# Four graph layers on one core: pieces of the edge matrix inside a turn, kernel products one by one, tables and norms in parts

## The chip, the core and the metric

One core of a Trainium2 chip runs one program. The time is that of one execution in device microseconds (us); the median of three runs stands for a kernel. The engines are TensorE (PE in the profile, PEld for its weight loads), VectorE (DVE), ScalarE (ACT), GpSimd (POOL), which issues the gathers, and SyncE (SP), which issues loads and stores. Each has its own instruction queue and waits on semaphores that others count up.

## The reference

A graph of 12500 nodes with 32 features; 212500 edges (src, dst), sorted by dst; each edge has 3 attributes. Four layers, each `x = layernorm(x + layer(x))`:

```python
h  = relu(gin(x, W1, b1, W2, b2)); x0 = gin(h, W3, b3, W4, b4)
   # gin: agg = segment_sum(x[src], dst); relu((agg + x) @ Wa + ba) @ Wb + bb
x1 = twice segment_sum(relu(x)[src] * dinv[src] * dinv[dst], dst)
x2 = three times bn(leaky(sconv(x)) + x)     # the third without leaky
   # sconv: sum over 8 corners of basis * (x @ W[64 kernels])[src], mean over dst, + x @ R + b
x3 = mean over 4 heads of segment_sum(att * hp[dst], src)   # att: softmax over the edges of a src
```

## The kernel before, in words

Edges are cut into 1664 tiles of 128, 16 tiles make a half (104 halves), 4 tiles a sub. Of two ways that the program holds, chosen at run time in `two_ways` (L434), the data take the one called close. `hold` (L489) is a wait with a count for the waiter's own progress. A `Signal` is a semaphore with a plan of its events for each pass.

**Linear passes** (gin1, gin2, gcn1, gcn2). A part of the edges is summed from gathered rows: GpSimd issues 16 indirect DMAs for each half (L740), TensorE multiplies each tile with its one-hot matrix (L827), VectorE adds the windows of 12 nodes into the accumulator (L1645). The other part goes through a dense edge matrix of counts. In gin1, the first pass (13 turns of 8 steps and 24 groups, `near_gin1`, L857 and L1660), that matrix is also made: VectorE codes one-hots (L1653, L1657), TensorE builds counts (L839), ScalarE evicts them (L1211) and stores them to DRAM (L1215). A unit is 32 windows; its matrix comes back in 9 pieces on ScalarE's queue (L1195, two buffers), TensorE multiplies each (L854, 11 matmuls) into one PSUM bank, and VectorE adds the 32 windows (L1709). Before the change unit i-1 is multiplied in turn i, one piece at the end of each of its 8 steps and the ninth at the last, and its 32 windows are added at the turn's end; the last unit follows behind the last turn. ScalarE begins each step with a piece's load and then waits for the step's basis (made by VectorE, L1517 to L1525, from edge attributes that SP loads) to store it (L1204); SP loads attributes and indices (L561) in one queue.

**Spline passes** (`moments`, L907 and L1760). The basis of two attributes times a one-hot of the window is made for two tiles at a time (L1778), rows are weighed with the third attribute's basis (L1567, `weight_rows`), TensorE multiplies both for each tile (L933) into one of four PSUM banks, and VectorE adds the 16 moments of 12 nodes (L1789) into one of two buffers of moments. When a half is full, 16 products with the kernels (L919, `times_kernels`), four behind each of tiles 5, 7, 9 and 11 of the next half, make its aggregate, which VectorE adds (L1797) ahead of that half's tile 15; ScalarE then clears the buffer (L1248, 2.28 us). SP loads the indices of a half (L586) when its ring slot's earlier gathers have landed, and the basis (L597) when VectorE has made the products of the half before. VectorE waits for all 16 gathers of a half ahead of its first rows.

**Node phases** (`node_phase`) run 14 blocks of 7 node tiles through the weights; the table that the next pass gathers from is stored whole once all of it is made. `layer_norm` is seven operations over 128x3136, after the node phase.

**Collecting and attention.** One gather pass brings rows and scores (L740 with tab_att) for five chunks of edges. Behind each chunk `attention_chunk` makes the weights (on VectorE, with TensorE's turns and ScalarE's exponentials) and `half_sums` sums the weighed rows: a one-hot by comparison of a row of places with the nodes (L1861, both in SBUF), the weighing with four heads (L1867), four heads' products (L953) and an add (L1855). SP loads the rows of half sums back between index loads (`collect_in_chunks`). After the fifth chunk come the final node phase (L1064, L1494), the residual add (L2148), the norm and the output store.

Of the kernel before, what the change touches and what calls it, by code (L numbers as in the profile page):

```python
# [26 lines left out]
ALU = mybir.AluOpType  # L27
# [3 lines left out]
P = 128  # L31
# [31 lines left out]
STEPS = 8  # L63
SPLIT1 = 3 * C + 1
# [11 lines left out]
SEAM = 8  # L76
HEADS = 4
# [48 lines left out]
def build(nc, x, src_tile, dst_tile, dst_base, half_base, src_row, dst_ext, attr_tile, gW1, gb1, gW2, gb2, gW3, gb3,  # L126
          gW4, gb4, sW, sR, sb_, sg, sbe, aw, fc_w, fc_b, abias, out):
    ctx = ExitStack()
    with ctx:
# [55 lines left out]
        def piece(p, r):  # L185
# [10 lines left out]
        weights = nodes[:, seg_at + (SCAL + HEADS) * MOST:seg_at + (SCAL + 2 * HEADS) * MOST]\  # L196
            .rearrange("p (c t) -> p c t", c=HEADS)
        seg_at += (SCAL + 2 * HEADS) * MOST
# [25 lines left out]
        mom = carve(2 * K12 * (GW + TW)).rearrange("p (h k n) -> p h k n", h=2, k=K12)  # L224
        vb = carve(SUB * K12 * TW).rearrange("p (s k j) -> p s k j", s=SUB, k=K12)
# [9 lines left out]
        after_row = carve(MOST)  # L235

# [90 lines left out]
        near_basis = ps[:, 7, 0:2 * G * KS].rearrange("p (h t k) -> p h t k", h=2, k=KS)  # L327

# [21 lines left out]
        mom_zero = Signal(sem("mom_zero"), {p: halves + 2 for p in SPLINE}, wide={})  # L350
# [28 lines left out]
        gathered = {p: [sem(f"got_{p}{r}") for r in range(RING)] for p in TABLE}  # L379
# [78 lines left out]

        def piece_uses(p, r):
# [12 lines left out]
        def sums_bank(p, s):  # L472

            return 6 if p == "gin1" else 6 + s % 2

# [61 lines left out]
        def _(sp):  # L537
# [5 lines left out]
            def store_table(p):  # L543
# [3 lines left out]
                sp.wait_ge(table_ready, n)  # L547
                sp.dma_start(TABLE[p].rearrange("(t p) c -> p t c", p=P), src).then_inc(stored, 16)

            def index_loads(p, close=True):  # L550
# [4 lines left out]
                if near and p == "gin1":  # L555
# [8 lines left out]
                    def turn_(i, ahead):  # L564
                        for o in range(STEPS):
                            k, h = STEPS * i + o, o % 2
                            if o < ahead:
                                load_idx(i, o + ring)
                            sp.wait_ge(bas_ready.sem, bas_ready.done(p, k - 2))
                            sp.dma_start(attr[:, h, :, :].rearrange("p t d -> p (t d)"),  # L570
                                         attr_tile[:, bass.ds(k * (G * 3), G * 3)]).then_inc(attr_in[h], 16)

                    for j in range(ring):
                        load_idx(0, j)
# [4 lines left out]
                with sp.Fori(0, turns) as i:  # L579
                    for j in range(hpt):  # L580
                        k, r, h = hpt * i + j, j % ring, j % 2
                        tile0 = k * G + first
                        use = (hpt // ring) * i + j // ring
                        if p != "apply":
                            sp.wait_ge(gathered[p][r], use * (16 * G))
# [40 lines left out]
            def collect_in_chunks():  # L626
# [19 lines left out]
                for q_ in range(q):  # L646
# [4 lines left out]
                    if late <= n // 2:  # L651
                        load_segments(q_ + 1)
                for j in range(chunk_halves(q)[1]):
                    load_rows(q, j)

            def rest(close):
# [20 lines left out]
                if not close:  # L677
                    sp.wait_ge(scal_copied.sem, scal_copied.done("collect", halves - 1))
                    for r in range(RING):
                        sp.wait_ge(rows_out[r], 16 * TURNS)  # L680
                    sp.wait_ge(table_ready, len(STORES) + 1)
                    index_loads("apply", close)
                sp.wait_ge(table_ready, len(STORES) + (1 if close else 2))
                full = NT - 1
                sp.dma_start(out[0:full * P, :].rearrange("(t p) c -> p t c", p=P),
                             xn[:, 0:full, :]).then_inc(out_stored, 16)
                sp.dma_start(out[full * P:N, :], xn[0:LAST_ROWS, full, :]).then_inc(out_stored, 16)
                sp.wait_ge(out_stored, 32)
# [5 lines left out]
        def _(pool):  # L694
# [14 lines left out]
            def gathers(p, close=True):  # L709
# [13 lines left out]
                if p != "gin1":  # L723
                    hold(pool, "pool", stored, 16 * (STORES.index(p) + 1))
                else:
                    hold(pool, "pool", ones_set, 1)
                with pool.Fori(0, turns) as i:
                    for j in range(hpt):
# [10 lines left out]
                        for t in range(G):  # L739
# [3 lines left out]
                            ).then_inc(gathered[p][r], 16)  # L743
# [9 lines left out]
        def _(pe):  # L753
# [103 lines left out]
            def near_gin1(p):  # L857
# [9 lines left out]
                def turn_(i, first=False):  # L867
                    for o in range(STEPS):
# [17 lines left out]
                for c in range(NCH):  # L886
                    dense(NEAR_TURNS[p] - 1, c)
# [19 lines left out]
            def moments(p):  # L907
# [4 lines left out]
                def times_kernels(k, h, part):  # L912

                    if part == 0:
                        hold(pe, "pe", mom_added.sem, mom_added.done(p, G * k - 1))
                        hold(pe, "pe", mom_zero.sem, mom_zero.done(p, k))
# [1282 lines left out]
```

## Time and profile before

| | us |
|---|---|
| median of 3 runs | 20319.13 (20294.94 to 20348.45) |
| the profiled execution | 20328.34, span 20326.5, mean granted clock 0.666 |
| first pass | 126 to 2822 |
| gin2, with its node phase | 2977 to 4948 |
| gcn1 and gcn2 | 4948 to 8055 |
| spline passes | 8137 to 11157, 11218 to 14333, 14402 to 17509 |
| collecting | 17612 to 20080, its last chunk to 20250 |
| final node phase, norm, store | 20250 to 20326.5 |

Busy over the span: TensorE 50%, VectorE 36%, ScalarE 9%, GpSimd 51%. Rows of groups give busy time, the mean of one in ns and the idle time ahead of them with what ended it; rows in order of time give start, length, engine and line.

### The profile page before, as it was taken

How to read it: one execution, taken by the hardware profiler on the slowest of the kernel's cores; microseconds unless marked ns; L12 is line 12 of the kernel's file. 1: busy time of each engine (PE TensorE's matmuls, PEld its weight loads, DVE VectorE, ACT ScalarE, POOL GpSimd, SP SyncE). 2: the span in 40 equal slices, each digit the busy share in tenths (PEclk: the TensorE clock that was granted, in tenths of full speed). 3: DMA queues.
4: the chain of work that ended last, by engine and by line, in shares of the span. 5: the costliest groups of instructions: out<-in, count | busy, mean ns of one | idle time of the engine just before them, and what ended most of it. 6: DMA issues, size and time to landing. Idle time of an engine off the chain costs nothing.

```text
span 20326.5 us, 218620 instructions
## 1 busy us (share of the span) xinstructions
PE 10255.4 (50%) x45542; PEld 6433.4 (32%) x45542; DVE 7250.2 (36%) x21322; ACT 1849.1 (9%) x1480; POOL 10323.2 (51%) x10674
## 2 busy tenths in 40 slices
PE   3444457775554554555555455555455555302224
PEld 1222222222333332434434333333334334202224
DVE  3333322222112112444444444444444444313437
ACT  3333320000000000000000000000000000000000
POOL 4444435554555554455554455555355555476773
PEclk6666667777767666666666666666666666556666
DMA  3444434443554554000000100000000000112111
GB/s 124 155 155 152 158 114 129 125 125 97 185 179 159 184 181 140 15 15 15 15 15 14 17 15 15 15 15 15 15 15 15 15 15 15 23 31 44 43 43 46
DMA packets 1184028, 1456.97 MB, mean 72 GB/s; under 512 B 415010, under 2 KB 627140, under 8 KB 1183173
## 3 DMA queue, kind: packets, MB, share of 16 engines
q10 hardware_dynamic: 565552, 1132.67, 16.0%
q0 software_dynamic: 338944, 197.81, 6.2%
q1 hardware_dynamic: 278678, 119.14, 2.6%
q14 instruction: 811, 6.64, 0.1%
q8 instruction: 43, 0.70, 0.0%
HBM read 1129.74 MB, written 319.05 MB: 71 GB/s over the span
## 4 chain that ended last, share of the span: by engine, by line
issue 15%; another core or an unknown queue 15%; PE 15%; DVE 9%; DVEq 4%; POOL 2%; ACT 0%; DMA 0%; SPq 0%; ACTq 0%; POOLq 0%
PE ps L933 10%; PE ps L919 4%; DVE work L1789 2%; POOL work L740 2%; DVE work L1778 1%; DVE work L1567 1%; DVEq L1805 1%; DVEq L1789 1%; DVEq L1793 1%; DVEq L491 1%; PE ps L953 1%; DVE nodes L1922 1%; DVEq L1806 1%; DVEq L492 0%
## 5 line engine op out<-in xcount | busy, mean ns | idle before, releaser
L740 POOL DMA_INDIRECT work<-tab_sp,idx x4992 | 4712.3, 944 | 4824.1 <-DMA idx<-in_src_tile 2973.2
L933 PE MATMUL ps<-work 128*128 128x192 f32 x9984 | 3418.0, 488 | 3813.8 <-DVE work L1789 1991.0
L933 PEld LDWEIGHTS ps<-work 128*128 128x128 f32 x9984 | 2382.0, 276 | 4769.0 <-DVE work L1789 2850.3
L1789 DVE TENSOR_TENSOR work<-work,ps 128x192 f32 x4992 | 1761.0, 353 | 4883.7 <-remote 2913.3
L740 POOL DMA_INDIRECT work<-tab_gcn,idx x1664 | 1587.1, 954 | 1340.2 <-PE ps L827 765.0
L740 POOL DMA_INDIRECT work<-tab_att,idx x1664 | 1771.9, 1065 | 848.1 <-issue 518.2
L854 PE MATMUL ps<-nodes,work 128*96 128x384 bf16 (+1 forms) x6664 | 1956.5, 418 | 413.3 <-issue 216.2
L919 PE MATMUL ps<-work,wk 128*32 128x144 f32 x10080 | 1979.0, 356 | 7.5 <-DVE work L1789 6.9
L740 POOL DMA_INDIRECT work<-in_x,idx x1248 | 1206.4, 967 | 1493.8 <-PE ps L827 1086.1
L1645 DVE TENSOR_TENSOR big<-big,ps 32x12 f32 (+2 forms) x3936 | 619.5, 157 | 3491.6 <-remote 1329.3
L839 PE MATMUL ps<-nodes 128*128 128x396 bf16 x2496 | 798.6, 465 | 1365.0 <-ACT nodes L1211 614.9
L1248 ACT ACTIVATE work<-zero 128x2496 f32<-128x2496 f32 x318 | 725.4, 2282 | 8339.4 <-remote 5584.5
L919 PEld LDWEIGHTS ps<-work,wk 128*32 128x32 f32 x10080 | 1250.7, 135 | 678.8 <-issue 415.6
L827 PE MATMUL ps<-work 128*32 128x12 f32 (+2 forms) x7872 | 573.7, 202 | 1705.7 <-DVE big L1645 1056.4
L740 POOL DMA_INDIRECT work<-tab_h,idx x1024 | 983.6, 960 | 836.7 <-PE ps L827 500.6
L1778 DVE TENSOR_TENSOR work<-work,ps 128x384 f32<-128x384 f32 x2496 | 1368.5, 548 | 7.9 <-issue 4.6
L854 PEld LDWEIGHTS ps<-nodes,work 128*96 128x96 bf16 (+1 forms) x6664 | 903.9, 142 | 1166.2 <-issue 855.8
L827 PEld LDWEIGHTS ps<-work 128*32 128x32 f32 (+2 forms) x7872 | 488.9, 140 | 2062.0 <-DVE big L1645 1214.9
L1709 DVE TENSOR_TENSOR big<-big,ps 96x12 f32 (+3 forms) x3360 | 551.9, 164 | 1645.1 <-issue 1189.8
L1211 ACT ACTIVATE nodes<-ps 128x1188 bf16<-128x1188 f32 x832 | 929.4, 1160 | 1718.5 <-remote 676.4
L953 PE MATMUL ps<-work 128*128 128x144 f32 x3584 | 537.7, 313 | 618.9 <-DVE work L1867 288.5
L1567 DVE TENSOR_TENSOR work<-work,ps 128x512 f32<-128x512 f32 x1248 | 849.6, 681 | 0.9 <-DVE ps L1771 0.5
(225 smaller groups left out, 5725.1 us busy)
## 6 DMA issues: line engine op xcount, KB each, us to landing
nodes<-counts_d ACTq DMA_DIRECT2D x468, 1056.0 KB
counts_d<-nodes ACTq DMA_DIRECT2D x104, 2376.0 KB
nodes<-counts_d ACTq DMA_DIRECT2D x144, 1320.0 KB
work<-counts_d ACTq DMA_DIRECT2D x117, 1056.0 KB
work<-tab_sp,idx POOLq DMA_INDIRECT x4992
work<-basis_d SPq DMA_DIRECT2D x312, 160.0 KB, 2.2
work<-edge_rows SPq DMA_DIRECT2D x112, 320.0 KB
edge_rows<-work ACTq DMA_DIRECT2D x104, 320.0 KB
```

What stands on the lines that cost most here:

```text
L740: pool.indirect_dma_start(out=rows(p, r)[:, t, 0:ROW[p]], out_offset=None, in_=TABLE[p], in_offset=bass.IndirectOffsetOnAxis(ap=idx[:, r, ...
L827: last = nc.tensor.matmul(ps[0:m, bank, q * LW:(q + 1) * LW], row(q), oh_near(p)[:, h, s * SUB + q, :], start=True, stop=True)
L839: last = nc.tensor.matmul(ps[:, 3 * (b % 2) + q, 0:w], lo_oh[:, (b // SUB) % 2, b % SUB, :], code_oh[:, b % 4, q * w:(q + 1) * w], start=T ...
L854: last = nc.tensor.matmul(to, part[:, t, 0:m], got, start=(t == 0), stop=(t == NT - 1))
L919: last = nc.tensor.matmul(ps[0:C, 4 + h, 0:GW], wk[:, l, kk, :], mom[:, 1 - h, kk, 0:GW], start=(kk == 0), stop=(kk == K12 - 1))
L933: nc.tensor.matmul(ps[:, t % SUB, 0:K12 * TW], u0[:, s % 2, t % SUB, :], vb[:, t % SUB, :, :].rearrange("p k j -> p (k j)"), start=True, s ...
L953: last = nc.tensor.matmul(ps[:, 4 + h, 0:GW], weighed[:, s, t % SUB, :], near_half[:, h, t, :], start=(t == 0), stop=(t == G - 1))
L1211: nc.scalar.activation(out_[:, :, :, b, :], ps[:, 3 * (b % 2):3 * (b % 2) + 3, 0:CODES // 3] .rearrange("p q (m w) -> p q m w", w=LW), ACT ...
L1248: return nc.scalar.activation(mom[:, h, :, :], zero[:, :].unsqueeze(2).broadcast_to([P, K12, GW + TW]), ACT.Copy)
L1567: v.tensor_tensor(u0[:, s % 2, :, :].rearrange("p t (a c) -> p t a c", c=C), rows(p, r)[:, t0:t0 + SUB, 0:C].unsqueeze(2).broadcast_to([P, ...
L1778: v.tensor_tensor(vb[:, t % SUB:t % SUB + 2, :, :], bs[:, h, t:t + 2, KS:].unsqueeze(3).broadcast_to([P, 2, K12, TW]), oh_close[:, h, t:t ...
L1789: v.tensor_tensor(to, to, got, ALU.add).then_inc(mom_added.sem, 1)
```

## The change

Five parts. (1) First pass: the pieces of unit i are multiplied in turn i, at groups 4, 6, 8, 11, 13, 15, 18, 20 and 23 of its 24 (in turn 0 at groups 15 to 23), and the unit's windows are added eight at a time behind groups 0 to 3 of the next turn. A piece's load is issued behind the eviction that goes with its product two pieces earlier. The basis's wait and store go behind the fifth eviction of a step, and the attribute loads from SP's queue to ScalarE's. (2) Spline passes: kernel products one by one, two behind each of tiles 3 to 6 and one behind each of tiles 7 to 14; four buffers of moments; the aggregate is added after tile 15; landings are counted by four tiles. (3) Tables are signalled and stored in two halves. (4) The norm's subtraction of the mean is one operation with the scaling of the sum; in gin2 the residual add and the centring are done block by block. (5) Collecting: blocks of nodes whose edges are done go through the final weights, the norm and the table behind each chunk (`whole_blocks`), and 77 of 98 tiles are stored ahead of the last chunk's; the attention weights and the row of places lie in PSUM.

```diff
+SLOTS = 3
+FIRST_DENSE = STEPS - 3
+WHOLE = (2, 5, 8, 11, BLOCKS)
...
+        def piece_at(o, x, first):
+            at = {SLOTS * FIRST_DENSE + c if first else 4 + 19 * c // (NCH - 1): c for c in range(NCH)}
+            return at.get(SLOTS * o + x)
...
@@ TensorE, near_gin1
-                        if not first:
-                            dense(i - 1, o)
-                            if o == STEPS - 1:
-                                dense(i - 1, NCH - 1)
+                            if piece_at(o, x, first) is not None:
+                                dense(i, piece_at(o, x, first))
...
-                for c in range(NCH):
-                    dense(NEAR_TURNS[p] - 1, c)
...
@@ VectorE, near_gin1
-                    if not first:
-                        add_dense(i - 1, SUB * (SUBS * hpt * i + SUBS * hpt))
+                            pos = SLOTS * o + x
+                            if not first and pos < UNIT[p] // OCT:
+                                add_dense(i - 1, [pos], SUB * (SUBS * hpt * i + (pos + 1)))
...
@@ ScalarE, store_counts
-                        if not first:
-                            load_piece(i - 1, o + 1)
-                        act.wait_ge(bas_ready.sem, bas_ready.done("gin1", k))
-                        act.dma_start(basis_d[...], bas[...]).then_inc(bas_out[h], 16)
                         for b in range(OCT):
+                            if b == SUB + 1:
+                                act.wait_ge(bas_ready.sem, bas_ready.done("gin1", k))
+                                act.dma_start(basis_d[...], bas[...]).then_inc(bas_out[h], 16)
+                                if not (last and o >= STEPS - 2):
+                                    act.dma_start(attr[...], attr_tile[...]).then_inc(attr_in[h], 16)
...
+                            c = piece_at(o, b // SLOTS, first) if b % SLOTS == SLOTS - 1 or b == OCT - 1 else None
+                            if c is not None and c + 2 < NCH:
+                                load_piece(i, c + 2)
+                            elif c is not None and not first and not last:
+                                load_piece(i + 1, NCH - 1 - c)
...
@@ TensorE, moments
-                            if t >= SUB and t % 2 == 1 and (t - SUB) // 2 < SUBS:
-                                times_kernels(k, h, (t - SUB) // 2)
+                            for _ in range(2 if SUB - 1 <= t < 2 * SUB - 1 else 1 if 2 * SUB - 1 <= t < G - 1 else 0):
+                                times_kernel(k, r, kernel)
+                                kernel += 1
...
+                pe.wait_ge(mom_zero.sem, mom_zero.done(p, RING - 1))
...
@@ VectorE, moments and weight_rows
+                        hold(dve, "dve", landed[r][s], rows_landed(p, turn + 1))
...
-                    hold(dve, "dve", gathered[p][r], (i + 1) * (16 * G))
...
-                            if t == G - 2:
-                                add_aggregate(k, h)
+                        add_aggregate(k, h)
...
@@ VectorE, norms
-                link(v.tensor_scalar(stat[:, :], stat[:, :], 1.0 / C, None, ALU.mult))
-                link(v.tensor_tensor(yn, yn, over_features(stat[:, :]), ALU.subtract))
+                link(v.scalar_tensor_tensor(y, over_features(stat[:, tiles], n), -1.0 / C, y, ALU.mult, ALU.add))
...
+                    if p in ("gin2", "apply"):
+                        dve.wait_ge(out_done.sem, out_done.done(p, b))
+                        link(v.tensor_tensor(yn[:, tiles, :], yn[:, tiles, :], xn[:, tiles, :], ALU.add))
+                        centre(tiles)
...
@@ SP, store_table
+                for half in range(2):
+                    tiles = slice(half * NT // 2, (half + 1) * NT // 2)
+                    sp.wait_ge(table_ready, 2 * n - 1 + half)
...
@@ collecting
+        weights = ps[:, 1:4, :].rearrange("p b n -> p (b n)")[:, 0:HEADS * MOST].rearrange("p (c t) -> p c t", c=HEADS)
+        places = ps[:, 7, 0:GW]
...
-                    v.tensor_tensor(near_half[:, h, :, :], iota_f[:, :].unsqueeze(1).broadcast_to([P, G, GW]),
+                    v.tensor_tensor(near_half[:, h, :, :], places.unsqueeze(1).broadcast_to([P, G, GW]),
...
                         half_sums("apply", q)
+                        whole_blocks(q)
...
-                node_phase("apply", close)
-                link(v.tensor_tensor(yn, yn, xn[:, :, :], ALU.add))
-                layer_norm()
-                table()
```

`whole_blocks` on VectorE takes a block's product from PSUM, adds the bias and the residual, centres and squares it (six operations of 224 columns); after the chunk's two or three blocks ScalarE takes the root, and two operations and the table's signal follow. On TensorE a block is 7 matmuls.

## Rows read from the trace of the kernel before

**Rows 1.** The page's part 5: line engine op out<-in xcount | busy, mean ns | idle before, releaser.

```profile
L740 POOL DMA_INDIRECT work<-tab_sp,idx x4992 | 4712.3, 944 | 4824.1 <-DMA idx<-in_src_tile 2973.2
...
L919 PE MATMUL ps<-work,wk 128*32 128x144 f32 x10080 | 1979.0, 356 | 7.5 <-DVE work L1789 6.9
```

**Rows 2.** Stages: start:end, us, busy PE PEld DVE ACT POOL (counts), clock, DMA share, GB/s.

```profile
126.00:2822.00 2696.00, 1213.38 (x6266) 574.28 (x6266) 1022.37 (x4030) 929.44 (x832) 1160.97 (x1200) 0.63 0.47 156
8137.00:11157.00 3020.00, 1760.45 (x6690) 1216.76 (x6690) 1268.53 (x3226) 241.79 (x106) 1526.04 (x1616) 0.68 0.08 15
17612.00:20080.00 2468.00, 517.66 (x3248) 475.22 (x3249) 875.36 (x1102) 81.11 (x164) 1771.93 (x1664) 0.59 0.20 43
20250.00:20327.00 77.00, 40.23 (x196) 40.10 (x195) 27.16 (x23) 0.38 (x1) 0.00 (x0) 0.51 0.19 22
```

**Rows 3.** One spline period in order of time: start, us, engine line, [idle before <-releaser].

```profile
9505.41 0.94 POOL L740 DMA_INDIRECT work<-tab_sp,idx  x1 [9.34 <-DMA idx<-in_src_tile]
...
9515.87 1.17 PE L919 MATMUL ps<-work,wk 128*32 128x144 f32 x8
...
9519.76 0.36 DVE L1789 TENSOR_TENSOR work<-work,ps 128x192 f32 x1 [3.84 <-remote]
...
9524.18 0.94 POOL L740 DMA_INDIRECT work<-tab_sp,idx  x1 [0.30 <-issue]
9528.24 0.85 DVE L1789 TENSOR_TENSOR work<-work,ps 128x192 f32 x2 [7.06 <-remote]
9528.39 2.28 ACT L1248 ACTIVATE work<-zero 128x2496 f32<-128x2496 f32 x1 [26.73 <-remote]
...
9534.49 0.94 POOL L740 DMA_INDIRECT work<-tab_sp,idx  x1 [9.37 <-DMA idx<-in_src_tile]
```

**Rows 4.** VectorE in order of time, the last two halves of the first spline pass.

```profile
11133.01 0.29 DVE L1797 TENSOR_TENSOR big<-big,ps 32x144 f32 x1 [0.33 <-issue]
...
11149.27 0.29 DVE L1797 TENSOR_TENSOR big<-big,ps 32x144 f32 x1 [0.54 <-issue]
```

**Rows 5.** The longest waits in the first pass, turns 2 to 11: us in total, times, longest.

```profile
POOL work L740 <- PE ps L827: 885.6, 61, 30.8
...
ACT nodes L1211 <- DVE bas L1525: 495.6, 45, 36.2
...
PE ps L839 <- ACT nodes L1211: 475.0, 168, 14.9
```

**Rows 6.** First pass: the adds at a turn's end, the tail's pieces, then gathers by stretch.

```profile
L1709 DVE TENSOR_TENSOR big<-big,ps 97x12 f32 x32 | 5.4, 168 | 23.9 <-issue 20.2 <-DVE big L1709 0.9
...
L854 PE MATMUL ps<-work 128*97 128x384 bf16 x97 | 24.1, 416 | 12.9 <-DMA work<-counts_d 12.9
...
685.00:735.00 50.00, 15.36 (x17) 0.65 0.35 118
766.00:798.00 32.00, 15.83 (x16) 0.65 0.51 166
2757.00:2823.00 66.00, 0.00 (x0) 0.72 0.50 174
```

**Rows 7.** Groups by line: the second node phase's norm, then the final node phase.

```profile
L1427 DVE TENSOR_TENSOR work<-nodes 128x3136 f32<-128x3136 f32 x1 | 3.4, 3426 | 0.0
...
L1064 PE MATMUL ps<-wh,big 128*128 128x32 f32 x196 | 40.5, 392 | 0.8 <-DVE big L1855 0.8
```

**Rows 8.** Collecting: GpSimd in order of time, gathers in a stretch, comparisons (L1861) in two.

```profile
18397.72 1.40 POOL L740 DMA_INDIRECT work<-tab_att,idx  x1 [29.27 <-DMA idx<-in_src_tile]
...
18405.22 2.33 POOL L740 DMA_INDIRECT work<-tab_att,idx  x1 [0.30 <-issue]
...
18393.00:18468.00 75.00, 58.09 (x41) 0.99 0.31 77
...
18393.00:18468.00 75.00, 36.01 (x15) 0.99 0.31 77
18498.00:18542.00 44.00, 0.00 (x0) 0.50 0.19 39
```

More of the change, by code:

```diff
@@ L378, in build @@
         basis_in = [sem("basis_in0"), sem("basis_in1")]
-        gathered = {p: [sem(f"got_{p}{r}") for r in range(RING)] for p in TABLE}
+        gathered = {p: [sem(f"got_{p}{r}") for r in range(RING)] for p in TABLE if p not in SPLINE}
+        landed = [[sem(f"landed{r}{s}") for s in range(SUBS)] for r in range(RING)]
         rows_in = [sem("rows_in0"), sem("rows_in1")]
@@ L723, in gathers @@
                 if p != "gin1":
-                    hold(pool, "pool", stored, 16 * (STORES.index(p) + 1))
+                    hold(pool, "pool", stored, 32 * (STORES.index(p) + 1))
                 else:
@@ L956, in half_sums, with whole_blocks @@
                                 last.then_inc(sums_ready.sem, 1)
+            def whole_blocks(q):
+                _, n, before = chunk_halves(q)
+                hold(pe, "pe", agg_added.sem, agg_added.done("apply", before + n - 1))
+                for b in range(WHOLE[q - 1] if q else 0, WHOLE[q]):
+                    hold(pe, "pe", out_done.sem, out_done.done("apply", b - 2))
+                    for j in range(BT):
+                        t = b * BT + j
+                        last = nc.tensor.matmul(ps[:, 4 + b % 2, j * C:(j + 1) * C], acc[:, t * P:(t + 1) * P], wh[:, :],
+                                                start=True, stop=True)
+                    last.then_inc(out_ps.sem, 1)
             def turn_rows(q):
@@ L1216, in turn_ @@
                                       staged_counts[:, h, :].rearrange("p (c n) -> p c n", c=NCH)).then_inc(counts_out[h], 16)
-                    load_piece(i, 0)
+                    if first:
+                        load_piece(1, 1)
+                        load_piece(1, 0)
                 turn_(0, first=True)
-                with act.Fori(1, NEAR_TURNS["gin1"]) as i:
+                with act.Fori(1, NEAR_TURNS["gin1"] - 1) as i:
                     turn_(i)
-                for c in range(1, NCH):
-                    load_piece(NEAR_TURNS["gin1"] - 1, c)
+                turn_(NEAR_TURNS["gin1"] - 1, last=True)
             def load_counts(p):
@@ L1481, in node_phase @@
                 if p in mom_zero.plan:
-                    dve.wait_ge(mom_zero.sem, mom_zero.done(p, halves + 1))
+                    dve.wait_ge(mom_zero.sem, mom_zero.done(p, halves + RING - 1))
                 for b in range(BLOCKS):
@@ L1594, in edge_pass @@
                         if p in SPLINE:
-                            hold(dve, "dve", gathered[p][r], (i + 1) * (16 * G))
+                            for s in range(SUBS):
+                                hold(dve, "dve", landed[r][s], rows_landed(p, i + 1))
                             hold(dve, "dve", basis_in[h], (2 * i + (r // 2 + 1)) * 16 + 16 * (HALVES // 2) * SPLINE.index(p))
@@ L1694, in near_gin1 @@
                 tl.close(NEAR_TURNS[p] - 1)
-                add_dense(NEAR_TURNS[p] - 1, added.events(p))
+                add_dense(NEAR_TURNS[p] - 1, list(range(UNIT[p] // OCT)), added.events(p))
             def add_unit(p, unit, sides, octs=None):
@@ L2003, in attention_chunk, with table, by_halves @@
                 v.tensor_tensor(dall, dall, seg, ALU.mult).then_inc(alpha_made, 1)
-            def table():
-                link(v.tensor_copy(stat[:, 0:1], epsc[:, :]))
-                dve.sem_inc(table_ready, 1)
+            def table(parts=1):
+                link(v.tensor_copy(colsum[:, 0:1], epsc[:, :]))
+                dve.sem_inc(table_ready, parts)
+            def by_halves(make):
+                for half in range(2):
+                    make(slice(half * NT // 2, (half + 1) * NT // 2))
+                    table()
             for r in range(RING):
```

203 lines of the change are left out of this document (128 added, 75 removed).

## The prediction

> **What bounds the kernel now.** I read the page's groups first, then the busy times by stage, then one period of each stage in order of time. The costliest group is the gathers of the three spline passes: 4992 indirect DMAs of 944 ns, 16 per half, with as much idle time ahead of them [rows 1]. By stage no engine is full: in the first spline pass (3020 us for 104 halves, so 29.0 us a half) TensorE is busy 58%, VectorE 42%, GpSimd 51%; the first pass and the collecting pass look the same, only that GpSimd is at 72% in the latter [rows 2]. So the times are set by waits, and these are read from one period [rows 3].
>
> There the reader is to see when results reach their waiters. GpSimd's burst of 16 gathers runs from 9505.41 to 9525.12, 19.7 us. TensorE works in order, and at 9515.87 it begins the four kernel products that stand behind tile 9 (t=9), so the products of tiles 7 and 8 are done by then; the add of tile 7 on VectorE starts only at 9519.76, and that of tile 8 at 9528.24: 12 us after its product, 3.1 us after the last gather's end. ScalarE's clear, which waits on something else, comes free 0.15 us later. The next burst starts at 9534.49, 29.1 us after the first, because its indices are loaded by SP behind a basis load that waits for VectorE's products. I read this as: while a burst runs, completions of TensorE reach the others late, whoever waits. The counter-check is the end of the pass, where no gather runs: two halves' results are added 16.3 us apart (11133.01 to 11149.27) instead of 29 [rows 4]. A period is thus burst (19.7) + hold (3.1) + the three tiles to t=11, the loads and the landing (6.3), and 12 us of it are not work.
>
> **The change, part by part.** All against the profiled execution's 20328.3 us (9 above the median of the three runs).
>
> *Kernel products spread.* 16 products take 1979.0/315 = 6.3 us per half [rows 1], and all stay; only their order changes: two behind each of tiles 3 to 6 and one behind each of tiles 7 to 14, so 8 stand ahead of tile 7 where 4 stood. In the stretch with prompt signals (from 9528 to about 9512 of the next period) VectorE passes t=8 to t=5; TensorE gets about as many products in it as before. If the hold is a matter of time, as rows 3 say, t=8 is still added 3 us after the burst, and the period stays. I take 0. Bounds: one tile more or fewer in the prompt stretch is 1268.5/104/16 = 0.76 us a half, times 312 halves 240 us to either side. Three more waits per half on VectorE and SP (four landing signals instead of one) and the later add of the aggregate lie in that bound; behind the waiting VectorE stand its own adds, for which TensorE waits, but the gathers land two halves ahead.
>
> *Four moment buffers.* At a pass's start TensorE now waits for four clears of 2.28 us [rows 3], where VectorE waited for two: two more are 4.6 us, three passes, with a little lag **+15** (0 to +18).
>
> *First pass.* GpSimd waits there for TensorE's sums (885.6 us), ScalarE for the basis (495.6 us) and TensorE for ScalarE's evictions (475.0 us) [rows 5]. At a turn's end 32 adds come in one block, with 5.4 us of work and 23.9 us idle ahead of them, and gathers thin out: 17 in the 50 us around it, 16 in 32 us of a stretch without it [rows 6], so some 17 us more, 12 times, 204 us. The adds go into the next turn's first four groups, eight at a time. There they cost between nothing (VectorE waits anyway) and all of it (29 us a turn); I take 12, which leaves 12 × 5 = **-60**. The tail has 66 us without a gather, in it nine pieces (97 matmuls, 24.1 us busy and 12.9 idle) and the last 32 adds; the pieces' 37 us and the adds of the unit before them go, about **-50** (-37 to -55). In turn 0 nine pieces are put into its last third, with loads two deep; in the tail they take 37 us, so **+40** (25 to 60). ScalarE's wait for the basis moves behind the fifth eviction, where it is long done. The rows don't say how much of TensorE's 475 us it causes; between nothing and a third I take half of that, **-80** (0 to -160). The attribute loads leave SP's queue, so SP's index loads no longer stand behind a basis wait; but the gathers wait for TensorE, not for indices, so nothing. On ScalarE they, and each piece's load, stand now behind the evictions: a load waits for that very piece's product, and the next eviction stands behind it; this may cost up to 1 us a piece, 9 × 12, +110. Together **-150**, from -450 to +110.
>
> *Node phases and layer norms.* In the second node phase the residual add and the centring (five passes of 3.4 us [rows 7]) go into the 14 blocks, which are spaced by TensorE and ScalarE at about 3 us with VectorE mostly idle: -15. Tables stored by halves let the first half leave earlier, ahead of gathers that wait for it, in seven places; no row prices that, between nothing and half a 3.4 us pass each, less a small instruction or two: -10. Together **-25** (-40 to +10).
>
> *The end.* The final node phase (196 matmuls, 40.5 us busy for 14 blocks [rows 7]), the add and the norm (22 us) and the store make up the last 77 us [rows 2]. Blocks of finished chunks are done earlier; three blocks (9 us), some small operations (4 us) and a store of a fifth remain, about 20 us, and chunk 3's blocks add 10 us to the chain after the last gather: **-47** (-60 to -20).
>
> *Collecting.* The attention weights and the row of places move from SBUF to PSUM. Where the half sums run now, every third gather takes 2.33 us instead of 0.94, in step with the 2.55 us comparison, which reads both inputs from SBUF; GpSimd also stands 29.3 us idle for its indices once, and such places come five or six times. But in that slow stretch the half sums go on at 5 us each (15 in 75 us), while beside gathers at full pace not one comparison starts in 44 us [rows 8]. By the Trainium skill's page "SBUF — State Buffer", section "SBUF: two separate sides", VectorE with two SBUF inputs shuts out a GpSimd operation that reads SBUF, and with an operand in PSUM it doesn't; the trace agrees in the direction (2.33 against 0.94), and the rule taken alone would give a gain here of the whole excess. By rows, 41 gathers beside 15 half sums take 58.1 us, 0.47 each over the 0.944 of [rows 1], so 1.3 us a half sum; some 80 of the 96 half sums of the first four chunks run so, -104. Against that the half sums lose the slow stretches in which they make headway. With signals held, a gathered half that has two half sums with it costs 19.7 + 3.1 + 2 × 5 = 33 us, against 75/41 × 16 = 29 now: 40 such halves, +160. The two together give +56; as GpSimd's idle places may fill a little, **+40** (-104 to +360).
>
> The sum: 0 + 15 - 150 - 25 - 47 + 40 = -167, so **20,161**.
>
> **Rivals.** *(1) Slower: full-pace gathers starve the half sums.* Place: the collecting pass, chunks 0 to 3. The row without a comparison in 44 us speaks for it; against it, that SP loads indices only after rows of the half sums, so GpSimd must pause. Price: if only one half sum gets through per burst, a gathered half with two costs a second hold, some 9 us, 40 times: +360 in place of +40, 20,480. It decides the sign from 5 us a half on. Its condition is that the gathers come to full pace once a comparison reads one input from PSUM. By the page just named they do. Chance 0.18.
>
> *(2) Much faster: the products hold the tiles.* If t=6 and t=8 come late because four products stand before each, 1.2 to 2.1 us a group, spreading takes some 2 to 3 us from every period: 312 × 2.5 = 780, so 19,380 (19,300 to 19,700 with other terms). For it: tiles 6 and 8 are the first behind a group. Against: TensorE had finished tile 8 some 12 us before its add. Chance 0.14.
>
> *(3) Nothing of the first pass is gained.* The adds only move, ScalarE's piece waits take the gain, and the tail alone remains: -167 + 150 - 50 + 40 gives 20,300. For it: in a stretch without the block of adds 16 gathers still take 32 us, so the adds bound few halves. Chance 0.16.
>
> **How the numbers follow.** The forecast has 0.52, with its own range 20,000 to 20,330. A measurement tells 0.3%, 61 us. Faster by more: 0.44 of the forecast, 0.14 of rival 2, 0.02 of rival 3, 0.60. Within: 0.08 and 0.10, 0.18. Slower: 0.18 of rival 1 and 0.04 of rival 3, where a tile is lost in the spline passes, 0.22. The range goes from 19,800 to 20,480: it leaves out most of rival 2 and the dearer half of rival 1.
>
> **What would show it.** Spline windows: 29.0 us a half, the add after t=8 still 3 us after the burst; a period of 27 or less means rival 2. First pass: turns some 12 us shorter, no 50 us for 17 gathers at their ends, and the 66 us after the last gather down to some 15. Collecting: gathers of 0.94 us beside comparisons, and either the pass's end within 60 us of now or, for rival 1, over 200 later. The last store 20 us after the last half sum. What would make me wrong above all is a changed period of the spline passes: each 0.1 us there is 31 us.

## The result, and where the time went

The changed kernel takes 20981.6 us (median of 8 runs, 20961.7 to 20995.1) against 20318.2 (8 runs): the ratio is 1.032, with an interval of 1.031 to 1.0336. It is slower by 3.2%, where 20,161 was forecast and 20,480 was the upper end. The profiled execution spans 20955.9 us, 629 more than the one of before. By first and last gathers of the passes that splits so:

| stretch | before | after | difference | forecast |
|---|---|---|---|---|
| start to the first gather of gin2 | 2957.4 | 2802.1 | -155 | -150 |
| gin2 with its node phase | 1979.0 | 1960.0 | -19 | -25 with the row below |
| gcn1 and gcn2 | 3117.5 | 3122.2 | +5 | |
| spline passes, to the first gather of collecting | 9576.7 | 10232.7 | +656 | +15 |
| collecting, first to last gather | 2448.9 | 2557.1 | +108 | +40 |
| behind the last gather | 247.2 | 281.8 | +35 | -47 |

The first row came as forecast; it is the sum of stretches that are taken apart below. The spline passes alone are as much as the whole loss. The busy times by stage of the kernel after, which answer to [rows 2] (first pass, first spline pass, collecting, behind its last gather; us, then busy us of PE, PEld, DVE, ACT and POOL with counts, clock, DMA share, GB/s):

```profile
126.00:2665.00 2539.00, 1141.70 (x6266) 553.46 (x6266) 1026.04 (x4007) 933.23 (x832) 1183.72 (x1200) 0.66 0.51 166
7965.00:11215.00 3250.00, 2158.62 (x6647) 1127.48 (x6647) 1296.70 (x3219) 243.85 (x107) 1530.77 (x1616) 0.64 0.08 14
18100.00:20674.00 2574.00, 515.11 (x2896) 465.88 (x2896) 823.30 (x1074) 86.67 (x173) 1642.05 (x1664) 0.57 0.19 40
20674.00:20956.00 282.00, 154.93 (x1112) 145.09 (x1112) 239.79 (x359) 10.21 (x19) 0.06 (x1) 0.78 0.18 43
```

In the spline pass the instructions are as many as before, and TensorE is busy 66% instead of 58%. The kernel products alone, as many as in [rows 1], take 1395.4 + 1370.3 = 2765.7 us of TensorE in place of 1979.0, so 8.8 us a half in place of 6.3:

```profile
L937 PE MATMUL ps<-nodes,wk 128*32 128x144 f32 x5088 | 1395.4, 395 | 2.7 <-DVE nodes L1881 2.7
L937 PE MATMUL ps<-work,wk 128*32 128x144 f32 x4992 | 1370.3, 394 | 0.0
```

One period of the pass in order of time, for [rows 3]:

```profile
9192.71 0.94 POOL L764 DMA_INDIRECT work<-tab_sp,idx  x1 [11.59 <-DMA idx<-in_src_tile]
...
9200.20 1.00 PE L952 MATMUL ps<-work 128*128 128x192 f32 x2 [2.80 <-issue]
...
9201.13 1.17 PE L937 MATMUL ps<-nodes,wk 128*32 128x144 f32 x4
...
9202.23 1.01 PE L952 MATMUL ps<-work 128*128 128x192 f32 x2
...
9203.17 1.17 PE L937 MATMUL ps<-nodes,wk 128*32 128x144 f32 x4
...
9204.27 1.01 PE L952 MATMUL ps<-work 128*128 128x192 f32 x2
...
9206.89 0.35 DVE L1881 TENSOR_TENSOR nodes<-nodes,ps 128x192 f32 x1 [2.47 <-issue]
...
9211.47 0.95 POOL L764 DMA_INDIRECT work<-tab_sp,idx  x1 [0.30 <-issue]
9215.55 0.85 DVE L1881 TENSOR_TENSOR nodes<-nodes,ps 128x192 f32 x2 [7.85 <-remote]
...
9218.93 1.01 PE L952 MATMUL ps<-work 128*128 128x192 f32 x2
...
9220.49 1.01 PE L952 MATMUL ps<-work 128*128 128x192 f32 x2
...
9221.85 0.33 SPq L607 DMA_DIRECT2D idx<-in_src_tile  x1
...
9224.57 0.95 POOL L764 DMA_INDIRECT work<-tab_sp,idx  x1 [12.15 <-DMA idx<-in_src_tile]
```

The burst is as long as before (9192.71 to 9212.42, 19.7 us), and so is the hold: the first add behind it starts 3.1 us after its end. But this add is that of tile 6 (the row at 9215.55 holds tiles 6 and 7; the one at 9206.89 is tile 5), where it was tile 8 in [rows 3]. From there to tile 11, which lets SP load the next indices, are two tiles more. The next burst begins 9.0 us after the release (9215.55 to 9224.57), where it was 6.3 (9528.24 to 9534.49). Between tiles 4, 5 and 6 TensorE's starts are 2.04 us apart, a tile and two products; the granted clock from 9200 to 9206 is 0.52, so nearly all of it at the lower level (1.2 GHz).

Counted over halves 20 to 99 of the three passes, 240 periods, the first add that starts after a burst's last gather is that of tile 8 in 182 before and of tile 6 in 185 after; the median lag behind the burst's end is 3.1 and 3.0 us; from that add to the next burst it is 6.9 and 8.9 us in the mean. The mean periods are 29.4 and 31.5 us.

Where are the two tiles lost? Not during the burst: between its first gather and the end of the hold 7.96 adds start before and 8.07 after, in the mean of the same periods. They are lost ahead of it. From the add of tile 11 to the next burst it is 4.3 us in both kernels, the time of SP's two loads, and in this stretch 3.83 adds start before and 2.05 after. Here are VectorE's adds from tile 11 on, before and after, and the busy times of the two stretches and of the one around tiles 4 to 6 (columns as in [rows 2]):

```profile
9530.30 0.35 DVE L1789 TENSOR_TENSOR work<-work,ps 128x192 f32 x1 [0.34 <-DVE ps L1771]
9531.63 0.85 DVE L1789 TENSOR_TENSOR work<-work,ps 128x192 f32 x2
9532.92 0.35 DVE L1789 TENSOR_TENSOR work<-work,ps 128x192 f32 x1
9534.15 0.35 DVE L1789 TENSOR_TENSOR work<-work,ps 128x192 f32 x1
```

```profile
9220.20 0.35 DVE L1881 TENSOR_TENSOR nodes<-nodes,ps 128x192 f32 x1 [0.88 <-PE ps L952]
9221.75 0.35 DVE L1881 TENSOR_TENSOR nodes<-nodes,ps 128x192 f32 x1
9223.31 0.35 DVE L1881 TENSOR_TENSOR nodes<-nodes,ps 128x192 f32 x1 [1.21 <-PE ps L952]
```

```profile
9530.30:9534.50 4.20, 3.98 (x12) 2.94 (x11) 3.47 (x10) 0.38 (x1) 0.01 (x1) 0.50 0.16 41
9220.20:9224.60 4.40, 4.40 (x13) 1.93 (x12) 2.66 (x6) 0.00 (x0) 0.03 (x1) 0.50 0.17 39
9200.00:9206.00 6.00, 5.80 (x18) 3.07 (x18) 2.05 (x5) 0.00 (x0) 4.57 (x5) 0.52 0.09 14
```

Before, four tiles follow the add of tile 11 ahead of the burst at 9534.49. After, two do, since VectorE waits for TensorE, which takes 1.56 us for a tile with one product (9218.93 to 9220.49). The clock is 0.50 in both. In the kernel before, only 0.8 of a half's 16 products start between the end of a hold and the next burst, in the one after 4.4.

First pass, for [rows 5] and [rows 6]: the longest waits over ten turns, then gathers in 50 us around a turn's end (728.9), in 32 us within a turn, and behind the last gather:

```profile
POOL work L764 <- PE ps L851: 760.5, 61, 17.6
...
PE ps L863 <- ACT nodes L1251: 409.1, 148, 17.6
...
711.00:761.00 50.00, 17.04 (x18) 0.53 0.27 85
766.00:798.00 32.00, 18.38 (x19) 0.69 0.56 179
2606.50:2665.00 58.50, 0.00 (x0) 0.76 0.67 235
```

ScalarE's wait for the basis (495.6 us) is gone from the list. Bursts start 36.8 us apart at a turn's end instead of 50; within a turn they are 28 to 37 apart. A turn (528.2 to 728.9) takes 200.7 us instead of 211.2 (522.3 to 733.5). From the last gather to the pass's last add it is 67.5 us (2606.4 to 2673.9) instead of 118.6 (2703.7 to 2822.3).

### The profile page after: what moved, and what is told of

The parts are those of the page before. It is cut to its first block and busy times, and to the rows that moved or that the text cites. A ratio compares the mean times of both kernels' runs of the same rounds, so it can differ in the third digit from the quotient of the medians.

```text
span 20955.9 us, 219612 instructions
## 1 busy us (share of the span) xinstructions
PE 11413.8 (54%) x45542; PEld 6181.2 (29%) x45542; DVE 7362.4 (35%) x21489; ACT 1874.5 (9%) x1498; POOL 10238.7 (49%) x10674
## 5 line engine op out<-in xcount | busy, mean ns | idle before, releaser
L952 PE MATMUL ps<-work 128*128 128x192 f32 x9984 | 4170.6, 534 | 3268.2 <-DVE work L1870 2167.3
L764 POOL DMA_INDIRECT work<-tab_att,idx x1664 | 1642.1, 987 | 1091.8 <-issue 519.8
L1881 DVE TENSOR_TENSOR nodes<-nodes,ps 128x192 f32 x2496 | 882.6, 354 | 2738.1 <-remote 1103.9
L1881 DVE TENSOR_TENSOR work<-work,ps 128x192 f32 x2496 | 882.6, 354 | 2508.4 <-issue 878.1
L937 PE MATMUL ps<-nodes,wk 128*32 128x144 f32 x5088 | 1395.4, 395 | 2.7 <-DVE nodes L1881 2.7
L937 PE MATMUL ps<-work,wk 128*32 128x144 f32 x4992 | 1370.3, 394 | 0.0
L863 PE MATMUL ps<-nodes 128*128 128x396 bf16 x2496 | 730.4, 432 | 1138.3 <-ACT nodes L1251 534.1
```

What stands on the lines that cost most here:

```text
L764: pool.indirect_dma_start(out=rows(p, r)[:, t, 0:ROW[p]], out_offset=None, in_=TABLE[p], in_offset=bass.IndirectOffsetOnAxis(ap=idx[:, r, ...
L863: last = nc.tensor.matmul(ps[:, 3 * (b % 2) + q, 0:w], lo_oh[:, (b // SUB) % 2, b % SUB, :], code_oh[:, b % 4, q * w:(q + 1) * w], start=T ...
L937: ins = nc.tensor.matmul(ps[0:C, 4 + r % 2, 0:GW], wk[:, l, kk, :], mom_of[(r - 1) % RING][:, kk, 0:GW], start=(kk == 0), stop=(kk == K12 ...
L952: nc.tensor.matmul(ps[:, t % SUB, 0:K12 * TW], u0[:, s % 2, t % SUB, :], vb[:, t % SUB, :, :].rearrange("p k j -> p (k j)"), start=True, s ...
L1881: v.tensor_tensor(to, to, got, ALU.add).then_inc(mom_added.sem, 1)
```

## The experiments

The runs were made on three chips, on which the kernel before took 20,546 us (the runs g_), 20,521 (h_ and b_) and 20,310 (i_ and j_); so ratios to it are compared. The spline period of the kernel before was read on the first chip of all alone. Theory A: the two products behind each of tiles 3 to 6 set TensorE's pace in the stretch with prompt signals, so the hold begins two tiles earlier. Theory B: the new waits or the aggregate's place cost it. Theory C: gathers at full pace starve the half sums. Theory D: the blocks between the chunks do.

**Products in four groups again** (g_grouped).

```diff
-for _ in range(2 if SUB - 1 <= t < 2 * SUB - 1 else 1 if 2 * SUB - 1 <= t < G - 1 else 0):
+for _ in range(SUBS if t in (5, 7, 9, 11) else 0):
```

> The changed kernel with the 16 kernel products again in four groups of four, behind tiles 5, 7, 9 and 11; four buffers of moments, landings by four tiles and the late aggregate stay. Theory A (the two products behind each of tiles 3 to 6 fill TensorE in the stretch with prompt signals, so two tiles fewer get through before the hold): the spline period falls from 31.5 back to about 29.3 us, the whole by 312 x 2.1 = 660 us to about 20,310. Theory B (the four landing waits on VectorE and SP, or the aggregate behind tile 15, cost the 2 us): the period stays within 0.3 us of 31.5 and the time at about 20,950.

Measured: ratio 1.0014 (1.0004 to 1.0023), mean period 29.6 us; the first add behind the burst is tile 8 in 166 of 240. The waits, the four buffers and the late aggregate are all still there, so theory B is out, and putting the products back takes the ratio from 1.0323 to 1.0014, though on another chip.

**The spread alone on the kernel before** (g_spread_only): products one by one, four buffers and the late aggregate, landings by halves as before; the loops are those of the change.

> The kernel before with the kernel products one by one, the four buffers of moments and the aggregate behind tile 15, and nothing else of the change (landings counted by halves as before). Theory A: period 31.4 us, the whole 20,319 + 660 = 20,980. Theory B, if the landing waits are it: period 29.3 and 20,330; if the aggregate's place is it, also 31.4, which the run with grouped products tells apart from A.

Measured: ratio 1.0377 (1.0351 to 1.0403), mean period 32.0 us, tile 6 in 154 of 240. With the run above, the spread is enough and is needed. As in the change, 7.9 adds start in a burst and 2.0 between tile 11 and the next burst.

**Products where the hold is** (g_late).

```diff
-for _ in range(2 if SUB - 1 <= t < 2 * SUB - 1 else 1 if 2 * SUB - 1 <= t < G - 1 else 0):
+for _ in range(K12 // 2 if t in (8, 9) else 0):
```

> The changed kernel with eight products behind tile 8 and eight behind tile 9, which TensorE reaches just before the hold, and none in the stretch with prompt signals. Theory A: TensorE is free there, one or two tiles more than in the kernel before get through before the hold (0.76 us each), so a period of 28 to 28.6 us and a whole of about 19,950 to 20,100. If the hold ends at a fixed time after the burst whatever stands there and the number of tiles through is set by VectorE alone: 29.3 us, 20,310. Theory B: 31.5 us, 20,950.

Measured: ratio 0.9943 (0.9922 to 0.9964), mean period 29.1 us. The time lies between the two first readings. Against the grouped products on the same chip (29.6 us) the direction is theory A's, the size less than it gave: one tile more, not two. In order of time, around a burst's end:

```profile
9307.16 0.94 POOL L764 DMA_INDIRECT work<-tab_sp,idx  x1 [0.30 <-issue]
9311.58 0.35 DVE L1881 TENSOR_TENSOR nodes<-nodes,ps 128x192 f32 x1 [11.96 <-remote]
...
9312.68 3.21 PE L952 MATMUL ps<-work 128*128 128x192 f32 x8 [5.40 <-DVE nodes L1881]
...
9317.34 0.94 POOL L764 DMA_INDIRECT work<-tab_sp,idx  x1 [9.23 <-DMA idx<-in_src_tile]
```

The add that the hold ends with at 9311.58 is that of tile 9 (199 of 240), and the next burst starts 5.8 us later. TensorE makes four tiles in 3.21 us there, 0.8 each, with no product between them.

**Two behind each of tiles 7 to 14** (i_shift).

```diff
-for _ in range(2 if SUB - 1 <= t < 2 * SUB - 1 else 1 if 2 * SUB - 1 <= t < G - 1 else 0):
+for _ in range(2 if 2 * SUB - 1 <= t < G - 1 else 0):
```

> The changed kernel with the 16 products two behind each of tiles 7 to 14, none behind tiles 3 to 6. Theory A (products in the stretch with prompt signals, tiles 12 to 5, take TensorE's time there): six products lie there in place of nine, at tiles 12 to 14, and none right ahead of tiles 4 to 7, so the period falls by most of the 2.1 us, to 29.3 to 30 us, ratio to the kernel before 1.00 to 1.015. If single products between tiles cost by their number whatever their place (each is a start and a stop of its own in TensorE's order), 31.5 us or more, ratio 1.03 to 1.04.

Measured: ratio 1.0079 (1.005 to 1.0107), mean period 30.0 us. As many products as in the change, set in pairs at eight places instead of twelve, and most of the loss gone: it is their place, not their being spread as such. But it isn't as theory A has it, tile for tile. The first add behind a burst is that of tile 6, 7, 8 or 9 (49, 56, 69 and 57 of 240). Between tile 11 and the next burst 2.5 adds start, with 5.3 products there, more than the change's 2.2; in the burst it is 8.9 adds instead of 8.1. And the granted clock is another: 0.70 in the first of these stretches where the change has 0.50, and 0.91 in the first 7 us of a burst where it has 0.71. What of the gain is the products' place and what the clock, the runs don't tell apart.

**The changed kernel on another chip** (h_after), without an edit.

> The changed kernel as it is, as the measure for the others on the same chip. If the spline period differs from the 31.5 us of its first profile, then by the chip and not by an edit; the ratio to the kernel before stays within 1.028 and 1.038.

Measured: ratio 1.0414 (1.0397 to 1.0432), outside what was expected; mean period 32.3 us. The first add behind the burst there is that of tile 6 (124 of 240), 5 (80) or 4 (20). The loss is one of whole tiles, and how many differs a little with the chip: as on the first, 2.0 adds start between tile 11 and the next burst, but 7.45 in the burst, where it was 8.07. Why stays open.

**The row of places in SBUF again** (g_places).

```diff
-v.tensor_tensor(near_half[:, h, :, :], places.unsqueeze(1).broadcast_to([P, G, GW]),
+v.tensor_tensor(near_half[:, h, :, :], iota_f[:, :].unsqueeze(1).broadcast_to([P, G, GW]),
```

> The changed kernel with the half sums' comparison reading the row of places from SBUF again (both inputs in SBUF), the attention weights still in PSUM. Theory C (gathers at full pace starve the half sums, which cost the collecting pass 108 us and 75 us of spill behind its last gather): every third gather takes 2.3 us again beside comparisons, the half sums run at 5 us each, the collecting pass from first to last gather falls from 2557 to about 2450 us and what follows the last gather from 282 to about 200, together some 180 us: 20,800. Theory D (the blocks of finished nodes between the chunks cost it): gathers 2.3 us, but the pass within 40 us of 2557.

Measured: ratio 1.0346 (1.0321 to 1.0372), the spline passes at 32.4 us. The whole is not the 20,800 expected, which left out that the spline passes are slower on this chip; the two stretches are: collecting 2457.8 us from first to last gather and 200.6 behind it. On the same chip the two kernels with the row in PSUM have 2563.4 and 282.1 (grouped), 2581.3 and 286.0 (late). So the row's place is worth some 190 to 210 us, and theory D is out: the blocks are the same in all three. The changed kernel's comparisons in two stretches of its first chunk, 27 and 26 us in which gathers go at full pace (columns: busy and count, clock, DMA share, GB/s), for [rows 8], and by group for the pass up to the last gather:

```profile
18903.00:18930.00 27.00, 0.00 (x0) 0.50 0.17 38
18961.00:18987.00 26.00, 0.00 (x0) 0.50 0.17 39
```

```profile
L764 POOL DMA_INDIRECT work<-tab_att,idx x1664 | 1642.1, 987 | 1091.8 <-issue 519.8 <-DMA idx<-in_src_tile 494.8 <-ACT nodes L1327 77.2
...
L1953 DVE TENSOR_TENSOR work<-ps,xc 128x2304 f32<-128x2304 f32 x82 | 209.4, 2553 | 46.8 <-issue 45.4 <-PE ps L973 0.8
```

**Both together** (h_best): the products of g_late and the row of places in SBUF.

> The changed kernel with eight products behind tile 8 and eight behind tile 9, and the comparison of the half sums reading the row of places from SBUF. If the two findings are independent, the spline passes give 29.0 us a half and the collecting pass with what follows its last gather some 190 us less than in the changed kernel: a ratio to the kernel before of 0.9943 - 190/20,546 = 0.985. If the collecting pass is held by the finished blocks instead, 0.994.

Measured: ratio 0.9859 (0.9843 to 0.9876), as expected, period 29.0 us, collecting 2478.0 and 201.0, where the changed kernel on this chip has 2583.9 and 283.2. The same groups of it, and its gathers in order of time:

```profile
L764 POOL DMA_INDIRECT work<-tab_att,idx x1664 | 1761.5, 1059 | 889.8 <-issue 524.8 <-DMA idx<-in_src_tile 345.5 <-ACT nodes L1327 19.5
...
L1953 DVE TENSOR_TENSOR work<-iota_f,xc 128x2304 f32<-128x2304 f32 x96 | 244.7, 2549 | 49.0 <-issue 35.1 <-ACT ps L1346 13.9
```

```profile
18311.91 0.94 POOL L764 DMA_INDIRECT work<-tab_att,idx  x1 [0.30 <-issue]
18313.16 0.95 POOL L764 DMA_INDIRECT work<-tab_att,idx  x1 [0.30 <-issue]
18314.41 2.27 POOL L764 DMA_INDIRECT work<-tab_att,idx  x1 [0.30 <-issue]
```

All 96 comparisons of the first four chunks start ahead of the last gather, where the changed kernel has 82: its gathers are 119 us less busy and idle 202 us more, 149 of that for their indices, and 14 half sums of 5.1 us follow the last gather.

**GpSimd waits between fours of gathers** (h_pace4 on h_best, b_pace4 on the kernel before). A gather's burst is made to wait for VectorE's products two halves back:

```diff
 for t in range(G):
+    if p in SPLINE and close and t and t % SUB == 0:
+        hold(pool, "pool", v_ready.sem, v_ready.done(p, G * (k - 2) + t - 1))
     pool.indirect_dma_start(
```

> The kernel of the run before this one, and in the spline passes GpSimd waits ahead of each further four gathers of a half for VectorE's products of four more tiles, two halves back, so the burst of 16 is cut into four of 5 us. If results come late because a long burst goes on (theory A's ground), no hold builds up: a period of 20 to 25 us, 312 x 4 to 9 us less, a ratio of 0.85 to 0.92. If the late results have another cause (TensorE's own queue, or a wait on VectorE), gathers only come later: a period of 29 us or more, a ratio of 0.985 or above.

Measured: ratio 0.9785 (0.9769 to 0.9802), mean period 28.7 us: hardly less. The burst stays 19.7 us in the median: by the time it gets to a wait, VectorE has mostly passed that tile, so little is cut, and nothing is told by this run.

> The kernel before with that wait of GpSimd alone. The same two readings: a period of 20 to 25 us and a ratio of 0.86 to 0.94 if the burst holds the results, 29 us or more and a ratio of 1.00 or above if not. Its products stand in groups of four behind tiles 5, 7, 9 and 11; if the hold is gone, their place matters little, and the period lies within 1 us of the run before this one.

Measured: ratio 0.9549 (0.9519 to 0.958), mean period 26.4 to 27.3 us by pass, 22 to 23 us from a burst's first to its last gather. The sign is that of a burst that holds results; 20 to 25 us was too much to expect, as only some bursts are cut, and the agreement with the run before it failed.

**The wait four tiles later** (j_pace_a: groups of four, row of places in SBUF, `+ t + 3` in place of `+ t - 1`).

> The changed kernel with products in groups of four, the row of places in SBUF, and GpSimd's wait ahead of each further four gathers, four tiles later than in the runs before. If a burst cut into pieces holds results less, this cuts more bursts: a period of 25 to 26.5 us as or below the 26.8 of the kernel before with the earlier wait, ratio 0.93 to 0.95. If the gain there came from the kernel before's landing by halves or its two buffers, 28.5 us, 0.98.

Measured: ratio 0.953 (0.9503 to 0.9556), 19372 us against 20310; mean period 26.7 to 27.3 us, median 25.7. It is ahead of both kernels that were compared, by a ratio that can't be told from that of the wait on the kernel before alone (0.9549). One cut in order of time:

```profile
9312.52 0.94 POOL L766 DMA_INDIRECT work<-tab_sp,idx  x1 [0.30 <-issue]
9314.90 0.36 DVE L1883 TENSOR_TENSOR nodes<-nodes,ps 128x192 f32 x1 [11.32 <-issue]
9316.31 0.35 DVE L1883 TENSOR_TENSOR nodes<-nodes,ps 128x192 f32 x1 [1.05 <-remote]
9317.11 0.84 DVE L1883 TENSOR_TENSOR nodes<-nodes,ps 128x192 f32 x2
...
9324.51 0.85 DVE L1883 TENSOR_TENSOR nodes<-nodes,ps 128x192 f32 x2
9324.78 0.94 POOL L766 DMA_INDIRECT work<-tab_sp,idx  x1 [11.32 <-DVE work L1872]
```

The hold ends 1.4 us after the last gather of the piece (9313.46 to 9314.90). VectorE then adds for 16 us without a wait for TensorE of over 2 us, and the next piece, of eight gathers, starts while it does. Not each piece is of four gathers: most are of 8 to 16.

**Another four tiles later** (j_pace_b, `+ t + 7`), and the same with the change's spread (j_spread_b).

> The same with the wait another four tiles later, so that every burst is cut. If the hold grows with the length of an uninterrupted burst: 21 to 25 us, ratio 0.87 to 0.93. If the cut gathers now come too late for the half that needs them: 27 us or more, ratio 0.95 or above.

> The run before this one with the products spread as in the change. Theory A says that the spread costs because tiles are counted against a hold: if no hold is left, the place of the products costs little, and the period is within 1 us of the run before it; if it stays 2 to 2.5 us above, the spread costs by TensorE's time and not by the hold.

Measured: ratios 0.9803 (0.9775 to 0.9832) and 0.9764 (0.9734 to 0.9794), mean periods 29.0 and 28.4 to 28.8 us. In the first, periods alternate between some 23.3 and 34.7 us: pieces of eight gathers, and runs of sixteen on end in every second period, so not every burst is cut. More cutting isn't better. With bursts cut this way the spread costs nothing against the groups, as theory A says; but a hold of 3 us is left behind the runs of sixteen, and in the first run GpSimd waits for VectorE in a third of the time (743 of 2300 us from 8200 to 10500), so this says little about the spread.

## Why the prediction was wrong

*What bounds the kernel, and the form of a period:* right. Burst 19.7 and hold 3.1 us are unchanged in the kernel after, and a period is burst, hold and the way from the held tile to tile 11 with the loads behind it. That a changed spline period would make me wrong above all was named too.

*Kernel products spread (0, bounds ±240; measured +640 of the spline passes' 656):* this step failed. I put that the 6.3 us of products "all stay; only their order changes", that "TensorE gets about as many products" in the prompt stretch, and so that "t=8 is still added 3 us after the burst". None of the three holds. The products take 8.8 us a half: at a granted clock of 0.50 a single one adds 0.75 us to a tile (1.56 us instead of the 0.80 of tiles without one), where a group of four took 2.06 us before (9511.02 to 9513.08), 0.52 each. Between the end of a hold and the next burst there are 4.4 of them where 0.8 were. So TensorE, not VectorE with its 0.76 us a tile, sets the pace there: two tiles fewer are added between tile 11 and the burst (2.05 instead of 3.83), and as a burst still lets eight through, the hold takes tile 6. Two more tiles then stand between it and tile 11, at about a microsecond each. My bound of one tile at 0.76 us was half the tiles, at too low a price: 2.05 × 312 = 640 instead of 240. Theory A had the right stretch in the main but the wrong end of it: the pairs behind tiles 3 to 6 do slow the first 7 us of a burst (3.8 adds instead of 5.0), but by its end as many adds have started as before (8.9 without the pairs, in i_shift). What they would cost alone was not tried.

*Four buffers (+15):* from a pass's first gather to its first add it is 93.6, 97.7 and 95.5 us, where it was 88.3, 89.1 and 89.1: 20 us in all, near the forecast and a little over its bound of 18. The landing waits lie in the same stretch. The gaps from a pass's last gather to the next one's first grew by another 13 us (109.8 to 115.1, 110.7 to 112.5, 171.2 to 176.8), which I had not put down.

*First pass (-150; measured -155 with the node phase behind it):* right, and near it by stretch. Turns 2 to 11 are 10.6 us shorter each (12 forecast) and the last one 11, turns 0 and 1 together 17 longer (+40 for turn 0), and the way from the last gather to the last add 51 shorter (-50). The 66 us that I took for it were only its part behind 2757. The -150 also leaves out the +110 that I gave the piece loads; with them my terms give -40, and nothing of that cost shows.

*Node phases (-25):* -19 in gin2 and +5 in the two gcn passes, within the bounds.

*Collecting (+40) and the end (-47; measured +108 and +35):* the mechanism was the one that I named, the middle was not. The gathers did come to full pace, 0.987 against 1.065 us. The Trainium skill's page "SBUF — State Buffer", section "SBUF: two separate sides", says that a VectorE instruction with at most one SBUF input, outside its two-port modes, doesn't contend with GpSimd. The trace agrees, by the same 0.987 against 1.065. But the gain for the gathers was more than lost. I put down the lost headway as 160 less 104; by the run with the row in SBUF and the two beside it, the row's place costs 106 to 124 us up to the last gather and 82 to 85 behind it. Without it the end is 201 us behind the last gather, 46 less than before: so the -47 was right for the blocks. In the changed kernel it is 28 us from the last comparison (20928.2) to the end; the rest is half sums that were late.

*The rivals:* rival 1 came in part, at little more than half its price, some 200 in place of 360. The larger loss was in no rival: the 0.04 of "a tile is lost in the spline passes" was its whole weight. Rival 2 had the sign of the place's effect backwards. Rival 3 didn't come.

## What to carry to other kernels

Spreading work over an in-order engine is only free where its partner waits for something else: look first for the stretch in which results do arrive, and keep it clear. Here the products cost least where both wait anyway (29.1 us a half, against 29.6 in groups and 32.0 spread, on one chip). Count what is put into a stretch in time against the partner's pace, not in instructions, and at the price of a single one: 0.75 us here, where one of a group took 0.52. And before a resource is freed that slows a background engine, ask what that engine does to the others at full speed.

## What the runs showed of the hardware

A burst of sixteen gathers from GpSimd goes along with late results: TensorE's products of a tile reach VectorE up to some 12 us after their end in the profile. With whole bursts the first add comes 3.0 to 3.4 us after the last gather in the median of each kernel, 2.3 in i_shift. In the runs with cut bursts, where VectorE waits behind a piece, this lag is 0.4 to 1.7 us in the median behind eight gathers and 1.9 to 3.0 behind sixteen (b_pace4 and the three j_ runs); and the wait of GpSimd alone made the kernel before 4.5% faster (b_pace4). VectorE's own results are not late in a burst: its basis, made from 9520.04 to 9520.59 in the kernel before, lets TensorE start at 9520.87. Gathers that are slowed by VectorE's comparisons (every third 2.27 us) hold nothing that the half sums notice: these run 5.1 us apart.

What carries the hold was not tried. The ends of matmuls in the profile are modelled, so whether the products themselves or only their signals are late isn't told either. The attention weights in PSUM were not tried alone, nor the pairs behind tiles 3 to 6 without the single products behind 7 to 14.
